# Two banks for every expert, a one-matmul turn of the query bias, and another order of the second attention in a two-layer gated block

## The edit

The `down` of every expert alternates between the two banks of pair 1, in both batches. Pair 1 is therefore not to be had for the second attention before the experts are done: both row maxima of batch 0 use pair 0, one after the other, and only pair 1 is cleared, at the end. The values and the weight sums of the second layer go to `own[1]`. Two of the eight mask copies move from ScalarE to VectorE. The query bias is loaded as 4 rows of 128 and turned by one matmul instead of four, with three more `stay_warm` before the rest. In the first attention, batch 1's exponential scores and both its products with the values are ahead of batch 0's `turn_xn2`, `turn_o(0, 0)` is ahead of the scores, several `stay_warm` go, and the load of the silu table and the first `swish` are ahead of `keep_o(0, 1)`. `up` runs three steps ahead of `down`. GpSimd does `power(1, 0)` ahead of the three weight roundings. Behind the experts, batch 1's `turn_xn` and `project_q` are ahead of batch 0's exponential scores, and batch 1's maxima are between its products with the values.

```diff
-        q_bias = sb("q_bias", [1, t["q_bias"].shape[1]])
+        q_bias = sb("q_bias", [GROUPS, 128])
...
         ps_up12 = [pairs[:, 2, p, :].rearrange("p (w k s) -> p w k s", w=2, k=H_TILES) for p in range(2)]
-        ps_expert = [[pairs[:, 1, p, 0:128] for p in range(2)], [own[:, 1, 0:128]] * 2]
+        ps_expert = [pairs[:, 1, p, 0:128] for p in range(2)]
...
         ps_q_bias = pairs[:, 1, 1, 0:GROUPS]
 
-        MAX_PAIR, EXP_PAIR = ((0, 1, 2, 0), (0, 1, 2, 0)), ((0, 1, 1, 0), (0, 1, 1, 2))
+        MAX_PAIR, EXP_PAIR = ((0, 1, 2, 0), (0, 0, 2, 0)), ((0, 1, 1, 0), (0, 1, 1, 2))
...
         MAX_AT = 768
-        MAX_FILL, EXP_FILL = (1, 2, 5, 6), (3, 4, 7, 8)
+        MAX_FILLED, EXP_FILLED = (("act", 1), ("act", 2), ("dve", 1), ("act", 4)), (("act", 3), ("dve", 2), ("act", 5), ("act", 6))
 
...
+            power(1, 0)
             round_weight(0)
             round_weight(1)
             round_weight(2)
-            power(1, 0)
             power(1, 1)
             spread(0)
...
+
+            def fill_mask(n, for_exp):
+
+                read, count = {(2, 0): (hidden_done, BATCHES * EXPERTS), (1, 1): (pair_cleared, 2)}[n, for_exp]
+                dve.wait_ge(read, count)
+                dve.wait_ge(mask_made, 1)
+                pair = (EXP_PAIR if for_exp else MAX_PAIR)[1][n]
+                nc.vector.tensor_copy(unit_scores[pair], mask_s[:, for_exp, :].unsqueeze(1).unsqueeze(1)
+                                      .broadcast_to([128, 2, GROUPS, 128])).then_inc(mask_filled["dve"], 1)
 
             def split_max(l, b):
...
             row_max(0, 0, 1)
             split_max(0, 0)
-            bias_v()
             split_k(0, 1)
             split_q(0, 1)
+            bias_v()
             row_max(0, 1, 0)
-            setup_factors()
             row_max(0, 1, 1)
             split_max(0, 1)
+            setup_factors()
             invert_sums(0, 0)
...
             earlier(0)
             beats(0)
-            invert_sums(0, 1)
-            normalise_output(0, 1)
             hide(1)
             rank_experts(0)
             choose(0)
+            invert_sums(0, 1)
+            normalise_output(0, 1)
             chosen_scores(0)
             middle(0)
             hide(2)
             halve(0)
             add_attention(0, 1)
             statistics2(0, 1)
-            aggregate2(0, 1)
             gain_experts(0)
             add_expert(0)
+            aggregate2(0, 1)
+            hide(3)
             add_eps2(0, 1)
-            hide(3)
+            add_expert(1)
+            hide(4)
             normalise2(0, 1)
-            add_expert(1)
             add_expert(2)
-            hide(4)
-            add_expert(3)
             hide(5)
             split_k(1, 0)
+            add_expert(3)
+            hide(6)
             compare(1)
             ties(1)
+            add_expert(4)
+            hide(7)
             earlier(1)
             beats(1)
-            hide(6)
             split_k(1, 1)
+            add_expert(5)
+            hide(8)
             rank_experts(1)
             choose(1)
-            add_expert(4)
             chosen_scores(1)
-            hide(7)
-            add_expert(5)
+            add_expert(6)
+            hide(9)
             middle(1)
             halve(1)
-            hide(8)
-            add_expert(6)
             add_expert(7)
-            weight_scales()
             statistics(1, 0)
             aggregate(1, 0)
             add_eps(1, 0)
+            hide(10)
             gain_experts(1)
-            hide(9)
+            weight_scales()
+            add_expert(8)
             normalise(1, 0)
-            hide(10)
-            add_expert(8)
+            hide(11)
             add_expert(9)
-            hide(11)
+            hide(12)
+            add_expert(10)
             clip_weight(0)
+            hide(13)
+            split_q(1, 0)
+            add_expert(11)
+            hide(14)
+            row_max(1, 0, 0)
+            add_expert(12)
+            hide(15)
             clip_weight(1)
-            add_expert(10)
+            add_expert(13)
             clip_weight(2)
-            split_q(1, 0)
-            hide(12)
-            add_expert(11)
-            add_expert(12)
-            hide(13)
-            row_max(1, 0, 0)
-            add_expert(13)
-            hide(14)
-            row_max(1, 0, 1)
-            hide(15)
             add_expert(14)
-            split_max(1, 0)
             add_expert(15)
             statistics(1, 1)
             aggregate(1, 1)
             add_eps(1, 1)
+            row_max(1, 0, 1)
             normalise(1, 1)
+            split_max(1, 0)
+            fill_mask(2, 0)
+            fill_mask(1, 1)
             split_q(1, 1)
             row_max(1, 1, 0)
...
-            act.dma_start(q_bias[:, :], t["q_bias"]).then_inc(bias_loaded, 16)
+            act.dma_start(q_bias[:, :], t["q_bias"].rearrange("o (g p) -> (o g) p", g=GROUPS)).then_inc(bias_loaded, 16)
...
-                for read, count in {(0, 0): [(pair_cleared, 4)], (1, 0): [], (0, 1): [(max_done, 5)], (1, 1): [(max_done, 6)],
-                                    (2, 0): [(hidden_done, BATCHES * EXPERTS)], (3, 0): [(exp_done, 5)],
-                                    (2, 1): [(exp_done, 6)], (3, 1): [(max_done, 7)]}[n, for_exp]:
-                    act.wait_ge(read, count)
+                read, count = {(0, 0): (k_split, 2 * BATCHES), (1, 0): (max_done, 5), (0, 1): (max_done, 6), (3, 0): (exp_done, 5),
+                               (2, 1): (exp_done, 6), (3, 1): (max_done, 7)}[n, for_exp]
+                act.wait_ge(read, count)
                 act.wait_ge(mask_made, 1)
                 pair = (EXP_PAIR if for_exp else MAX_PAIR)[1][n]
                 nc.scalar.activation(unit_scores[pair], mask_s[:, for_exp, :].unsqueeze(1).unsqueeze(1)
-                                     .broadcast_to([128, 2, GROUPS, 128]), ACT.Copy).then_inc(mask_filled, 1)
+                                     .broadcast_to([128, 2, GROUPS, 128]), ACT.Copy).then_inc(mask_filled["act"], 1)
 
...
             fill_k(0)
             fill_q(0)
+            keep_xn(0, 0)
             fill_k(1)
+            round_k(0, 0)
             fill_q(1)
-            keep_xn(0, 0)
-            round_k(0, 0)
             round_q(0, 0)
             keep_xn(0, 1)
...
             exponentials(0, 1, 1)
             keep_xn2(0)
-            keep_o(0, 1)
             table(1)
             keep_scores(0)
             swish(0)
+            keep_o(0, 1)
             swish(1)
+            swish(2)
             keep_normed(0, 1)
-            swish(2)
             weight_tanh(0)
             swish(3)
             weight_sum(0)
             swish(4)
             weight_sum(1)
             swish(5)
-            weight_sum(2)
+            round_k(1, 0)
+            swish(6)
             keep_xn2(1)
-            round_k(1, 0)
             keep_scores(1)
             round_k(1, 1)
-            swish(6)
             swish(7)
+            weight_sum(2)
             swish(8)
             keep_v()
-            weight_tanh(1)
             swish(9)
             fill_mask(0, 0)
             swish(10)
+            weight_tanh(1)
+            swish(11)
             keep_xn(1, 0)
+            swish(12)
+            round_q(1, 0)
+            swish(13)
+            quantised_weight(0)
+            swish(14)
+            swish(15)
             fill_mask(1, 0)
-            swish(11)
-            round_q(1, 0)
-            swish(12)
-            quantised_weight(0)
-            swish(13)
+            table(2)
             quantised_weight(1)
-            swish(14)
+            fill_mask(0, 1)
+            keep_xn(1, 1)
+            keep_max(1, 0)
+            round_q(1, 1)
+            exponentials(1, 0, 0)
+            fill_mask(3, 0)
+            exponentials(1, 0, 1)
+            fill_mask(2, 1)
             quantised_weight(2)
-            fill_mask(0, 1)
-            swish(15)
-            table(2)
-            fill_mask(1, 1)
-            keep_max(1, 0)
-            fill_mask(2, 0)
-            exponentials(1, 0, 0)
-            keep_xn(1, 1)
-            exponentials(1, 0, 1)
-            fill_mask(3, 0)
-            round_q(1, 1)
             keep_o(1, 0)
-            fill_mask(2, 1)
             fill_mask(3, 1)
             keep_max(1, 1)
...
 
-            def clear_pairs():
-
-                pe.wait_ge(k_split, 2 * BATCHES)
-                pe.wait_ge(v1_done, 1)
-                pe.wait_ge(w_scaled, 1)
-                pe.wait_ge(expert_added, EXPERTS)
-                for p in range(2):
-                    for j in range(2):
-                        zero_bank(pairs[:, p, j, :]).then_inc(pair_cleared, 1)
+            def clear_pair():
+
+                pe.wait_ge(expert_added, BATCHES * EXPERTS)
+                for j in range(2):
+                    zero_bank(pairs[:, 1, j, :]).then_inc(pair_cleared, 1)
 
             def turn_q_bias():
                 pe.wait_ge(bias_loaded, 16)
-                pe.wait_ge(pool_setup, 1)
```

(109 more changed lines are left out.)

## The program it belongs to

```python
# x (16, 128, 128), ctx_1024 (16, 128, 128); attention has 16 heads of 8
def _L0_ffn_ref(x, w12, w3, gate_w):              # 8 experts, the best 2 of them weighted
    scores = jnp.einsum('btd,ed->bte', x, gate_w)
    topk_scores, topk_idx = jax.lax.top_k(scores, TOP_K)
    topk_probs = jax.nn.softmax(topk_scores, axis=-1)
    total_probs = jnp.sum(jax.nn.one_hot(topk_idx, E, dtype=topk_probs.dtype) * topk_probs[..., None], axis=-2)
    h12 = jnp.einsum('btd,ehd->bteh', x, w12)
    h1, h2 = (h12[..., :H], h12[..., H:])         # H = 256
    hidden = jax.nn.silu(h1) * h2
    expert_out = jnp.einsum('bteh,edh->bted', hidden, w3)
    return jnp.sum(total_probs[..., None] * expert_out, axis=-2)
...
x = x + jnp.tanh(g_xattn[0]) * _L0_xattn_ref(_layernorm(x), ctx_1024, ctx_1024, Wq, bq, Wk, bk, Wv, bv, Wo, bo)
x = x + jnp.tanh(g_ffn[0]) * _L0_ffn_ref(_layernorm(x), w12, w3, gate_w)
# the second attention adds a 128 x 128 mask to its scores and has no biases
x = x + jnp.tanh(g_xattn[1]) * _L1_xattn_ref(_layernorm(x), ctx_1024, ctx_1024, mask, ..., WQ, WK, WV, WO)
# a gated feed-forward of 512 with ternary weights and 8-bit activations
x = x + jnp.tanh(g_ffn[1]) * _L1_ffn_ref(_layernorm(x), w_gate, w_up, w_down)
```

## Where the time went without the edit

| | us |
|---|---|
| time, median of 3 runs | 100.35 |
| profiled execution: its time | 100.67 |
| its span on the slowest core (core 1) | 98.9 |
| spans of the 8 cores | 95.7 to 98.9 |
| TensorE (PE) busy | 81.7 (83%), 718 matmuls |
| VectorE (DVE) busy | 52.3 (53%) |
| ScalarE (ACT) busy | 46.8 (47%) |
| GpSimd (POOL) busy | 11.6 (12%) |
| chain that ended last | PE 42%, DVE 26%, issue 13%, ACT 12%, POOL 4% |

### Its profile

How to read it: one execution, slowest core, us unless ns; L and a number is a source line. 1 busy time by engine, 2 the same in 40 slices (tenths; PEclk the granted TensorE clock), 3 DMA queues, 4 the chain that set the end, 5 groups by cost and what they waited for, 6 DMA issues and landing times.

```text
span 98.9 us, 1941 instructions; the slowest of 8 cores (95.7 to 98.9 us)
## 1 busy us (share of the span) xinstructions
PE 81.7 (83%) x718; PEld 59.7 (60%) x718; DVE 52.3 (53%) x166; ACT 46.8 (47%) x91; POOL 11.6 (12%) x29
## 2 busy tenths in 40 slices
PE   5999987887998979996997899448973999797590
PEld 2378973554667969985796889236840655432250
DVE  0240479782313876694645939740149054279961
ACT  0563433730838274533156546998264452274110
POOL 7442040000100003000090000020000010020000
PEclk9999999999999999999999999995799555999999
DMA  0935999716930000000000000000000000000000
GB/s 0 306 68 180 372 317 251 205 44 171 338 112 0 0 3 0 3 0 0 7 0 0 0 7 0 0 0 7 0 0 0 0 0 0 0 3 7 0 27 27
DMA packets 5291, 6.07 MB, mean 61 GB/s; under 512 B 545, under 2 KB 4641, under 8 KB 5154
## 3 DMA queue, kind: packets, MB, share of 16 engines
q1 hardware_dynamic: 4992, 5.42, 18.1%
q10 hardware_dynamic: 290, 0.53, 1.4%
HBM read 5.81 MB, written 0.13 MB: 60 GB/s over the span
## 4 chain that ended last, share of the span: by engine, by line
PE 42%; DVE 26%; issue 13%; ACT 12%; POOL 4%; POOLq 1%; DVEq 0%; ACTq 0%
DVE neg_max_sb L382 7%; PE pairs L1136 7%; PE pairs L975 5%; PE own L1088 4%; PE pairs L1153 4%; PE pairs L1015 4%; PE own L1025 4%; ACT L840 3%; ACT pairs L788 3%; DVE q_stack_sb L355 2%; POOL w_round_sb L306 2%; PE pairs L1049 2%; PE pairs L1000 2%; PE own L1107 1%; PE pairs L1074 1%
## 5 line engine op out<-in xcount | busy, mean ns | idle before, releaser
L1136 PE MATMUL pairs<-xn2T_sb,w_sb 128*128 128x128 f32 x128 | 17.0, 278 | 0.5 <-DVE hidden_sb L505 0.5
L1136 PEld LDWEIGHTS pairs<-xn2T_sb,w_sb 128*128 128x128 f32 x128 | 15.5, 192 | 1.0 <-issue 0.7
L975 PE MATMUL pairs<-idle_sb 128*128 128x512 bf16 x38 | 12.7, 440 | 0.0
L382 DVE TENSOR_REDUCE neg_max_sb<-pairs 128x8 f32<-128x1024 f32 x8 | 9.6, 1220 | 2.5 <-PE pairs L1049 2.5
L856 ACT ACTIVATE silu_sb<-pairs 128x256 f32<-128x256 f32 x16 | 6.0, 382 | 9.5 <-PE pairs L1136 9.3
L1088 PE MATMUL own<-probs_sb,v_one_sb 128*32 128x128 f32 x128 | 9.5, 330 | 0.5 <-ACT probs_sb L816 0.5
L788 ACT ACTIVATE pairs<-mask_scaled_sb 128x1024 f32<-128x1024 f32 x8 | 8.2, 1026 | 2.3 <-DVE neg_max_sb L382 1.4
L1088 PEld LDWEIGHTS own<-probs_sb,v_one_sb 128*32 128x32 f32 x128 | 7.0, 131 | 2.4 <-ACT probs_sb L816 1.5
L816 ACT ACTIVATE probs_sb<-pairs 128x1024 f32<-128x1024 f32 x8 | 8.0, 1024 | 0.9 <-PE pairs L1077 0.9
L505 DVE TENSOR_TENSOR hidden_sb<-silu_sb,pairs 128x256 f32<-128x256 f32 x16 | 6.6, 414 | 2.4 <-PE pairs L1153 1.9
L1153 PE MATMUL own<-w_sb,hidden_sb 128*128 128x128 f32 x32 | 5.2, 284 | 1.5 <-DVE x_sb L519 1.5
(11 more groups left out here) (145 smaller groups left out, 128.6 us busy)
## 6 DMA issues: line engine op xcount, KB each, us to landing
w_sb<-in_w12T SPq DMA_DIRECT2D x1, 2048.0 KB, 13.4
w_sb<-in_w3T SPq DMA_DIRECT2D x1, 1024.0 KB, 17.1
proj_sb<-in_proj SPq DMA_DIRECT2D x1, 576.0 KB, 8.4
proj_sb<-in_proj ACTq DMA_DIRECT2D x2, 256.0 KB, 3.7
w_gu_sb<-in_gate_upT SPq DMA_DIRECT2D x1, 512.0 KB, 9.2
w_dn_sb<-in_w_downT SPq DMA_DIRECT2D x1, 256.0 KB, 9.6
wide_sb<-in_wide SPq DMA_DIRECT2D x1, 130.0 KB, 6.8
x_sb<-in_x SPq DMA_DIRECT2D x2, 64.0 KB, 3.6
```

The source lines that it names most:

```text
L382: nc.vector.tensor_reduce(out, unit_scores[MAX_PAIR[l][n]], AX.X, ALU.max, negate=True).then_inc(max_done, 1)
L975: nc.tensor.matmul(bank, zeros, zeros.unsqueeze(1).broadcast_to([128, 4, 128]), start=True, stop=True, skip_group_check=True)
L1136: last = nc.tensor.matmul(ps_up12[n % 2][:, half, k, :], w12[:, e, at:at + 128], xn2T[:, b, :], start=(half == 0 and k == 0), stop=True, s ...
```

## Timing with the edit

The kernel now needs 6.3% less time.

The changed kernel takes 93.74 us (median of 4 runs, 93.57 to 94.64) against 100.28 us of the kernel before beside it; the ratio is 0.9365, with a 95% interval of 0.9273 to 0.9457. It is faster by about 6.5 us. The profiled execution took 94.64 us, with a span of 92.9 us on its slowest core (core 7), and spans of 89.9 to 92.9 us on the eight.

A forecast was written before the change was run, and what follows sets the result against it. TensorE was taken to pace the experts from 32 to 64 us, with a serial run of batch 1's query, scores and maxima behind them. Savings 0.2 + 1.2 + 1.7 + 2.0 = 5.1 gave 95.2 us, range 92.7 to 98.2.

The forecast's parts named there:

- Behind the experts: Second attention: batch 1's query ahead of batch 0's exponentials, its maxima some 9.5 us behind the last down; 2.0 us saved.
- a low clock: Behind the experts: idle TensorE stays slow past 64 us, second attention 4 us longer, 101.2 us; slower by over 1%: 0.04.
- The head: Kernel start: bias turn of 1.79 us becomes one matmul of about 0.4, three more warm-ups of 0.43; 0.2 us saved.
- Before the experts: End of first attention: copy of o behind the first silu, batch 1's exponentials earlier; experts start 1.2 us sooner.
- Among the experts: Expert stage: clearing matmuls leave TensorE's list, two banks remove batch 1 down products' waits for adds; 1.7 us saved.

## Looking back

### Why the prediction was right in its direction and range, and where it was wrong

The forecast was 95.2 us, with 92.7 to 98.2; the kernel takes 93.74 us. It summed four terms: 0.2 us at the head, 1.2 before the experts, 1.7 among them and 2.0 behind them.

**The main cause is TensorE's clock in the second attention, about half of the gain, and the sum didn't have it.** Before, all eight cores of the profiled execution were at a granted clock of 0.5 (1.2 instead of 2.4 GHz) for 3.4 to 6.8 us, beginning at 62.4 to 66.9 us, and once more beginning at 76.1 to 79.2 us. After, two cores were, once. With the kernel before kept step for step, and 14 matmuls on zeros put in the places behind the experts where TensorE stood idle, both stretches were gone on all cores and the time fell from 100.62 to 96.84 us, a ratio of 0.9628 (0.9557 to 0.9699). That is 3.8 us, against 6.5 for the whole change, without any of the change. The spans of single cores, sorted by their mean granted clock (18 runs before, 3 with the idle time filled, 4 after), say the same:

| kernel | clock | core executions | median span, us |
|---|---|---|---|
| before | 0.935 to 0.955 | 94 of 144 | 97.7 |
| before | 1.00 | 1 of 144 | 93.0 |
| before, idle time filled | 0.99 and over | 19 of 24 | 93.9 |
| after | 0.99 and over | 17 of 32 | 90.1 |

At equal, full clock the change is worth about 3 to 4 us (93.0, which is one execution, or 93.9, against 90.1), and the clock gives the rest. What TensorE did before the drop, core 7, 60 to 64 us, in the kernel before (columns: us, then busy time of PE, PEld, DVE, ACT and POOL, granted clock, DMA share, GB/s):

```profile
60.00:64.00 4.00, 1.84 (x37) 1.54 (x37) 2.58 (x10) 3.97 (x7) 0.55 (x1) 0.90 0.00 0
```

the same with the idle time filled, every step in its old place:

```profile
60.00:64.00 4.00, 3.50 (x24) 2.32 (x23) 3.37 (x10) 3.97 (x7) 0.00 (x0) 1.00 0.00 0
```

It was busy for 1.84 of 4 us, in pieces with no gap over 1.2 us, and was at half clock from 63.2 to 70.0 us; with 3.50 us it kept its clock. The forecast named a low clock only as a danger of the new kernel, and read the slow projection of batch 1's query of before (1.82 us for 8 matmuls, 1.16 after) as work to be moved, not as half-rate work, though the clock slices of the page before show both stretches.

**Behind the experts: right in sign, too small, and without the clock.** Forecast 2.0 us, from batch 1's query going ahead of batch 0's exponentials; measured 3.1 (32.7 to 29.6 us from the last down to the last VectorE instruction, medians of the cores). Batch 1's maxima did come sooner, 9.3 us behind the last down against 12.7, where 9.5 had been expected. But the kernel before with its idle time filled, at full clock, needs only 28.95 us from the last down to the last VectorE instruction: the new order with the work that it moved behind the experts (batch 0's second row maxima and the clearing) is not shorter than the old one. All that the change gives here is therefore also to be had from the clock alone. The changed kernel needs its filler: without the five matmuls on zeros right behind the experts, all eight cores had the first slow stretch again, the distance was 31.0 us and the kernel took 94.87 us. It also needs its order: with batch 0 put first again and the filler kept, five cores had both stretches and three had one, the distance was 36.0 us, and the kernel took 99.91 us in its fastest run. There both the order and the clock cost time. The one core that was at full clock until 74.7 us ended batch 1's maxima 12.6 us behind the last down, not 9.3, and the cores with both stretches needed 2.1 to 2.8 us more to the last VectorE instruction than those with one.

**The head: the term was mis-sized, 0.2 us for 0.9.** Forecast: a bias turn of 1.79 us becomes 0.4, and three more warm-ups of 0.43 stand in its place (these figures make 0.1, not 0.2). Measured by putting the old head alone back (four warm-ups, the turn in four matmuls, four warm-ups): the first add of an expert comes 0.88 us later and the last VectorE instruction 0.56 later; the kernel takes 95.0 us, 1.3 more, though the intervals of the two ratios to the kernel before overlap. The durations show what the term left out. Before, on four of the eight cores, a matmul of 512 columns still took 0.43 us, start to start, at 6.3 to 8 us, and on core 1 the first projection of the keys, 8 matmuls, took 1.91 us; after, all eight cores are at 0.22 us by 7.1 us, and the projection takes 1.13 us. Start to start, 0.43 us for 512 columns is 1.2 GHz and 0.22 is 2.4. The Trainium skill, "TensorE: Matmul & The Clock Gate", Part 1, gives 426.7 and 215.7 ns for these two, and has the low rate as the default state that activity releases; this trace agrees on both, with 0.43 us from the first matmul on and 0.22 later. With the old head back, the five cores that were at half rate behind 6.3 us ended the first query split at 12.1 to 12.6 us, and the other three at 10.7 to 11.2, as in the changed kernel (10.4 to 11.2). The step that failed was costing all warm-ups at 0.43 and the work behind them at one rate.

**Before the experts: too large, 1.2 us for 0.7.** Forecast: with the copy of the output (0.60 us) no longer ahead of the table load (1.28 us), and batch 1's exponentials sooner, the experts start 1.2 us sooner. The table load came 3.0 us forward (28.59 to 25.58, medians), about 2.1 of them without the head; what each move gave was not separated. By the first add only 0.72 is left. The gain turned into a new wait: the third down, ready sooner, stands 1.68 us for the first add (core 7), and that waits in VectorE's list behind batch 1's attention add. The median also stands between two groups of cores: four have the first add at 33.1 to 33.5 us, the other four, which are at half clock from about 17 to 21 us, at 34.8 to 35.1.

**Among the experts: right, 1.7 us for 1.8.** From the first add to the last down it is 25.32 us instead of 27.10. The wait of the last down for an add fell from 1.18 us to 0.24. With batch 1's downs on one bank again and everything else as changed, the stretch was 28.6 to 29.1 us on cores 4 to 7, some 0.5 us of it from the last down at half clock, and longer than before the change: the new order of the adds is built on the second bank. The spans of these cores had a median of 95.05 us, against 90.6 with two banks. What the bank would give under the old order was not tried, nor how the 1.8 us are divided between the bank, the clearing that left and the run ahead.

The four parts by the medians of the cores: 0.9 + 0.7 + 1.8 + 3.1 = 6.5 us. The forecast of 5.1 was as near to that as it was because one term too large stood against two too small, which is luck. The term behind the experts came out on the right side although the clock stood in no term.

### What to carry to other kernels

Where a stage is a chain across engines, read the granted clock and the durations of like matmuls ahead of any order of work: half-rate stretches that begin just behind the busiest stage are worth a trial with matmuls on zeros in the idle places, in a bank that nobody holds. Here that alone gave 3.8 us of 100, and the five of them ahead of the last down cost nothing, as TensorE waited there anyway (27.1 us from the first add to the last down with and without them). Compare two orders only at the same clock, since an order can win by the clock alone. And follow a step brought forward to the next joint of the batches: 2.1 us at the table load were 0.7 at the first add.

### What was not expected of the hardware

- The clock fell although TensorE was never idle for long. Before, core 7, no gap between its matmuls from 60 to 64 us was over 1.2 us, 1.84 of 4 us were busy, and half clock followed for 6.8 us, from 63.2 us on.
- At the start the column of the granted clock says 1.00 while 512-column matmuls take 0.43 us, start to start. The trace's first record of the clock comes at 3.9 to 7.0 us in the changed kernel and at 4.1 to 12.3 us in the kernel before. Ahead of it the rate is to be read from durations. With the old head put back, four matmuls at 6.3 us took 1.9 us on three of the cores.
- The changed kernel has a slow stretch that the kernel before hasn't: four of its eight cores are at half clock from about 17 to 21 us. Their table load starts at 26.2 to 26.5 us, that of the other four at 24.5 to 24.9. It is there with the old head too (three of eight cores), and in none of the profiled executions of kernels that keep the first attention of before, so it goes with the new order there, out of which several `stay_warm` were taken. Putting them back was not tried.
